# Two-block transformer on one core: a new order of work within a tile of the second attention, and a gate stage with more products on GpSimd and six silu buffers

## The chip, the cores and the metric

The kernel runs on one core of a Trainium2 chip. Time is the device time of one execution in microseconds; the kernel before took 663.49 us (median of three runs, 663.29 to 664.59). Engines are called TensorE (PE), VectorE (DVE), ScalarE (ACT), GpSimd (POOL) and SyncE (SP, which only launches transfers here). Each engine works through its own list in order and waits on semaphores.

## The reference, cut to what matters

```python
x = x + L0_xattn(layernorm(x), ctx, keep_mask)      # 1 head of 256, 77 keys
x = x + L0_ffn(layernorm(x))                        # sigmoid(r) * (relu(k)**2 @ Wv), token shift
x = x + L1_xattn(layernorm(x), ctx, ctx, add_mask)  # 16 heads of 64, 77 keys
x = x + L1_ffn(layernorm(x))                        # below

# L1_ffn: x 4 x 1024 x 256, hidden 704; fq(v, clip): round to int8 steps of sigmoid(clip) * max|v| / 127
gate = einsum(fq(x), wq(w_gate)); up = einsum(fq(x), wq(w_up))
out  = einsum(fq(silu(gate) * up), wq(w_down))      # the maxima go over the whole tensor
```

x has 4096 rows, 32 tiles of 128 rows by 256 columns.

## The kernel before, in words

All of x stays in SBUF. There are five parts: a prologue; a stage that runs first attention and first feed-forward tile by tile; the **second attention** (about 290 to 556 us); the **gate stage** (about 557 to 622 us), which makes silu(gate) * up and its maximum; and the down stage. Only the second attention and the gate stage are changed. All orders are written out by hand, engine by engine.

**Second attention.** `steps3` runs `step3(s)` for s = -2 to 36 on every engine. In step s tile s is at its softmax, tile s+2 at its layer norm (ln3), tile s-1 at the scaling of its probabilities (called i = s-1), and tile s-3 at the end (called j = s-3), where the attention output is added to x and the fourth layer norm (ln4) is made. The 16 heads go in three groups of 5, 5 and 6 heads (385, 385 and 462 columns), the probabilities in halves of 770 and 462 columns.

- TensorE: `scores(0)`, `scores(1)`, `scores(2)` of tile s, six matmuls and a mask matmul each, from the transposed x16 (`xT3`); then 30 matmuls of the attention output of tile s-2. One set of score banks for even and one for odd tiles.
- VectorE: `largest(q)` takes the maxima of a head group (L1192), `scale_largest` multiplies the five maxima of group 0 by a constant (L1199, 5 elements), `shift(q)` subtracts the maxima (L1207), `sums(q)` sums the exponentials (L1215), `reciprocals` (L1223). Besides: statistics and aggregates of ln3 and ln4 (L1033, L1038), their epsilons (L1242, L1260), x16's low part (L1229), the attention output's add to x (L1232), the largest |x| of a finished tile (L1267).
- ScalarE: `exps_by_head` makes the five heads of group 0 from the bank with sums (L802), `exps(1)` and `exps(2)` the others (L811); `high(e)` writes the f16 high part of the scaled probabilities of tile s-1 (L819); then xn3, x16's high part, xn4 (L833, L838, L844).
- GpSimd: after the reciprocal it scales it (L634), multiplies the probabilities of tile s-1 by it in place in two halves (`scale_probs`, L620), and makes the low parts (`low(e)`, L629) that are left over after `high(e)`. Three small operations make the reciprocal root and shift of both layer norms (L647, L651, L654).
- SyncE launches the transposes: x16 of tile s+1 (`transpose_x`, L509), then the high and low parts of tile s-1 (L498, L503).

Steps 3, 5 and 7 also find the scales of one weight matrix each (VectorE, L1153), steps 4, 6 and 8 make its integers (ScalarE, L781), and steps 5, 7, 9 and 6, 8, 10 widen and transpose it.

**Gate stage.** Eight groups of four tiles (512 columns), six chunks m of 128 hidden rows. TensorE makes gate and up of each chunk, two matmuls each, three banks for each in turn. ScalarE makes silu of the gate bank into `sil` (`silu`, L863). The product goes two ways: for even m VectorE multiplies the up bank by its scale and by `sil` (`even_chunk`, L1306); for odd m ScalarE first copies the scaled up bank to SBUF (`copy_up`, L869) and GpSimd multiplies (`odd_chunks`, L675). VectorE takes the maximum of each finished chunk (`largest_h`, L1311) and makes the integers of x for group g+2 (`quantise`, L1295), which GpSimd widens by a transfer (L669) and SyncE transposes (L530). `sil` has three buffers: silu m waits for the product of chunk m-3.

Of the kernel before, what the change touches and what calls it, by code (L numbers as in the profile page):

```python
# [32 lines left out]
def two_block_kernel(nc, x, ctx_in, keep_mask, add_mask, Wq0, bq0, Wk0, bk0, Wv0, bv0, Wo0, bo0,  # L33
# [22 lines left out]
    GW = GT * P  # L56
# [3 lines left out]
    GATE, UP = (1, 2, 6), (3, 4, 5)  # L60

# [7 lines left out]
    with ExitStack() as ctx:  # L69
# [220 lines left out]
        sil = wk(3 * GW).rearrange("p (u t) -> p u t", u=3)  # L290
# [12 lines left out]
        def sems(*names):  # L303
# [24 lines left out]
                  "h_even_ready", "h_odd_ready", "hmax_ready", "hmax_steps", "hmax_spread", "h_scale_steps",  # L328
# [91 lines left out]
        def h_done(g, m):  # L420


            return n4["h_odd_ready" if m % 2 else "h_even_ready"], g * (NI // 2) + m // 2 + 1
# [120 lines left out]
        def _(pool):  # L544
# [69 lines left out]
            def step3(s):  # L614
# [41 lines left out]
                if is_tile(i):  # L656
                    low(1)
# [13 lines left out]
            def odd_chunks(g):  # L671
                for m in range(1, NI, 2):
                    pool.wait_ge(n4["silu_ready"], NI * g + m + 1)
                    pool.wait_ge(n4["up_copied"], g * (NI // 2) + m // 2 + 1)
                    nc.gpsimd.tensor_tensor(hT[:, m, g * GW:(g + 1) * GW], sil[:, m % 3, :], up_copy[:, m // 2, :],  # L675
                                            ALU.mult).then_inc(n4["h_odd_ready"], 1)
                    if m == 1 and g + 2 < NG:
                        widen_x(g + 2)

            widen_x(1)  # L680
            for g in range(NG):
                odd_chunks(g)
# [9 lines left out]
        def _(act):  # L692
# [100 lines left out]
            def step3(s):  # L793
# [65 lines left out]
            def silu(g, m):  # L859
                act.wait_ge(n4["gate_done"], NI * g + m + 1)  # L860

                wait(act, *h_done(g, m - 3))
                nc.scalar.activation(sil[:, m % 3, :], banks[GATE[m % 3]][:, :], ACT.Silu,  # L863
                                     scale=sgx[:, m:m + 1]).then_inc(n4["silu_ready"], 1)

            def copy_up(g, m):
                act.wait_ge(n4["up_done"], NI * g + m + 1)
                wait(act, *h_done(g, m - NI))
                nc.scalar.activation(up_copy[:, m // 2, :], banks[UP[m % 3]][:, :], ACT.Copy, scale=sux[:, m:m + 1])\  # L869
# [12 lines left out]
            act.wait_ge(n4["x_scale_steps"], 2)  # L882
# [13 lines left out]
        def _(dve):  # L896
# [279 lines left out]
            def step3(s):  # L1176
# [48 lines left out]
                if is_tile(s + 2):  # L1225
                    stats(n, "ln3", s + 2, st3)
                if is_tile(s + 1):
                    dve.wait_ge(n["x16_high"], s + 2)
                    v.tensor_tensor(x16[:, 1, :], xn3, x16[:, 0, :], ALU.subtract).then_inc(n["x16_ready"], 1)  # L1229
# [4 lines left out]
                if is_tile(s + 2):  # L1234
                    wait(dve, n["ln3_shift"], s + 2)
                    moments(n, "ln3", s + 2, st3, mv3)
                if is_tile(s):
                    largest(0)
# [5 lines left out]
                if is_tile(s):  # L1244
                    scale_largest()
                if is_tile(j):
                    dve.wait_ge(n["x_after_attn3"], j + 1)
                    apart(dve)
                    stats(n, "ln4", j, st4)
                if is_tile(s):  # L1250
                    largest(1)
                if is_tile(j):
                    wait(dve, n["ln4_shift"], j)
                    moments(n, "ln4", j, st4, mv4)
                if is_tile(s):
                    shift(1)
                if is_tile(j):
                    dve.wait_ge(n["ln4_moments"], j + 1)
                    wait(dve, n["rstd34_ready"], s + 2)
                    v.tensor_scalar(ve34[:, 1:2], mv4[:, 1:2], EPS, None, ALU.add).then_inc(n["ln4_var_eps"], 1)  # L1260
                if is_tile(s):
# [40 lines left out]
            def even_chunk(g, m):  # L1302
# [4 lines left out]
                                       sil[:, m % 3, :], ALU.mult, ALU.mult).then_inc(n["h_even_ready"], 1)  # L1307
# [22 lines left out]
            for g in range(NG):  # L1330
                hidden(g, g + 2 < NG)
            largest_h(NG - 1, NI - 1)
# [37 lines left out]
        def _(pe):  # L1370
# [239 lines left out]
```

## Time and profile before

| | |
|---|---|
| time, median of 3 runs | 663.49 us (663.29 to 664.59) |
| the profiled execution | 663.29 us, span 661.4 us |
| busy over the span | PE 554.0, PEld 399.9, DVE 502.2, ACT 361.0, POOL 358.7 us |
| tiles of the second attention | 7.50 to 7.53 us from reciprocal to reciprocal in the last 22 intervals, 7.31 to 9.99 in the first nine |
| second attention, from the first reciprocal's end (301.85) to the last's (541.58) | 239.7 us |
| gate stage, per group | 6.78 us |
| granted TensorE clock | 0.947 over the span |

How to read it: the span is one execution on the core, and the time adds what lies around it. Busy time is summed over an engine's instructions; neighbouring instructions of an engine overlap a little, so the distance from start to start is what one costs.

### The profile page before, as it was taken

What the parts mean: (1) busy time and instruction counts of PE and PEld (TensorE: products, weight loads), DVE (VectorE), ACT (ScalarE), POOL (GpSimd) and SP (SyncE); (2) the same over time, 40 slices, a digit from 0 to 9 for tenths busy, and PEclk for the clock granted to TensorE, in tenths of its full rate; (3) what the DMA queues carried; (4) which work ended last, traced back from release to release, by engine and by line L of the source; (5) the groups of instructions that cost most, each with busy time, mean ns of one, the idle gap of its engine ahead of it and who ended that gap; (6) DMA issues with size and microseconds to landing.
All of it is one profiled execution on the core that took longest, in us unless ns stands there. A gap on an engine that the chain in (4) does not pass through costs nothing. (4 is left out here: it accounts for less than half of the span.)

```text
span 661.4 us, 12295 instructions
## 1 busy us (share of the span) xinstructions
PE 554.0 (84%) x3492; PEld 399.9 (60%) x3492; DVE 502.2 (76%) x1454; ACT 361.0 (55%) x952; POOL 358.7 (54%) x520
## 2 busy tenths in 40 slices
PE   3874999999999999957898899999999974888396
PEld 2654877777778787834565666666666653323174
DVE  3585878878887887738888878888888864699666
ACT  1211343343334334336677877777777762687692
POOL 2011443443344345326777988888888882365431
PEclk9956999999999999969999999999999998899779
DMA  8900000000000000052566865565555742432098
GB/s 279 348 23 0 2 1 1 0 0 0 0 0 0 0 0 2 1 148 56 97 119 135 154 120 105 115 116 98 97 104 114 113 87 47 85 81 67 16 325 296
DMA packets 134473, 55.46 MB, mean 84 GB/s; under 512 B 117214, under 2 KB 130069, under 8 KB 134421
## 3 DMA queue, kind: packets, MB, share of 16 engines
q1 hardware_dynamic: 129573, 45.36, 31.4%
q0 software_dynamic: 3744, 9.31, 4.1%
q8 instruction: 23, 0.38, 0.2%
q10 hardware_dynamic: 1104, 0.17, 0.1%
q14 instruction: 29, 0.24, 0.1%
HBM read 12.88 MB, written 4.19 MB: 26 GB/s over the span
## 5 line engine op out<-in xcount | busy, mean ns | idle before, releaser
L1372 PE MATMUL bank<-arena,work 128*128 128x256 f16 (+2 forms) x1536 | 228.5, 302 | 34.3 <-DMA work<-work 34.1
L1372 PEld LDWEIGHTS bank<-arena,work 128*128 128x128 f16 x1536 | 149.1, 99 | 101.9 <-issue 18.8
L1372 PE MATMUL bank<-work 128*128 128x256 f32 (+5 forms) x704 | 136.1, 338 | 11.3 <-POOL work L588 8.4
L565 POOL TENSOR_TENSOR small<-small 128x1 f32<-128x1 f32 x64 | 35.1, 549 | 158.0 <-DVE small L1044 158.0
L1372 PEld LDWEIGHTS bank<-work 128*128 128x128 f32 (+1 forms) x704 | 100.0, 197 | 28.5 <-issue 9.8
L629 POOL TENSOR_TENSOR work<-work 128x770 f16<-128x770 f32 x64 | 86.9, 1357 | 2.5 <-ACT work L819 1.3
L620 POOL TENSOR_TENSOR work<-work,small 128x770 f32<-128x770 f32 x64 | 77.6, 1231 | 2.7
L819 ACT ACTIVATE work<-work 128x770 f16<-128x770 f32 x64 | 46.0, 719 | 52.3 <-POOL work L620 52.1
L802 ACT ACTIVATE work<-bank,small 128x77 f32<-128x77 f32 x160 | 63.7, 409 | 8.4 <-DVE small L1199 8.4
L1215 DVE TENSOR_REDUCE small<-work 128x5 f32<-128x385 f32 x64 | 37.7, 589 | 31.2 <-ACT work L811 31.1
L1192 DVE TENSOR_REDUCE small<-bank 128x5 f32<-128x385 f32 (+1 forms) x96 | 54.1, 564 | 3.2 <-PE bank L1372 3.2
L1033 DVE BATCH_NORM_STATS2 small<-x_sb 128x6 f32<-128x256 f32 (+1 forms) x128 | 52.1, 407 | 1.1 <-ACT arena L711 0.4
L1372 PE MATMUL bank<-work,arena 128*128 128x154 f32 (+3 forms) x272 | 47.9, 303 | 0.6 <-ACT work L711 0.6
L737 ACT ACTIVATE work<-bank 128x256 f32<-128x256 f32 x32 | 12.3, 384 | 63.1 <-PE bank L1372 63.1
L675 POOL TENSOR_TENSOR arena<-work 128x512 f32<-128x512 f32 x24 | 30.1, 1266 | 26.5 <-ACT work L869 26.5
L1372 PEld LDWEIGHTS bank<-work,arena 128*128 128x128 f32 x272 | 40.4, 201 | 2.9 <-issue 1.4
L863 ACT ACTIVATE work<-bank,small 128x512 f32<-128x512 f32 x48 | 32.0, 686 | 18.5 <-POOL arena L675 9.9
L1207 DVE TENSOR_TENSOR work<-bank,small 128x385 f32<-128x385 f32 x64 | 38.4, 600 | 4.3 <-DVE small L1192 0.5
L1102 DVE SCALAR_TENSOR_TENSOR arena<-bank,small,arena 128x308 f32 (+1 forms) x32 | 17.2, 539 | 31.8 <-ACT arena L760 31.8
L811 ACT ACTIVATE work<-work,small 128x385 f32<-128x385 f32 x64 | 38.1, 650 | 1.5 <-DVE work L1207 1.5
L1048 DVE TENSOR_SCALAR work<-x_sb,small 128x256 f32 (+1 forms) x64 | 32.9, 513 | 5.5 <-POOL small L565 2.0
L1114 DVE SCALAR_TENSOR_TENSOR work<-work,small 128x128 f32<-128x128 f32 x128 | 36.3, 346 | 0.0
(163 smaller groups left out, 1018.1 us busy)
## 6 DMA issues: line engine op xcount, KB each, us to landing
work<-work POOLq DMA_DIRECT2D x16, 384.0 KB, 4.3
x_sb<-in_x SPq DMA_DIRECT2D x4, 1024.0 KB, 12.1
out_x<-x_sb SPq DMA_DIRECT2D x8, 512.0 KB, 4.3
work<-work POOLq DMA_DIRECT2D x7, 256.0 KB, 2.3
work<-work SPq DMA_TRANSPOSE x104, 3.5
xn<-xn POOLq DMA_DIRECT2D x3, 384.0 KB, 3.5
arena<-in_L_xattn_Wk SPq DMA_DIRECT2D x1, 1024.0 KB, 9.7
arena<-in_L_xattn_Wq SPq DMA_DIRECT2D x1, 1024.0 KB, 11.4
```

The costliest lines, as they stand in the source:

```text
L565: nc.gpsimd.tensor_tensor(rs, ve, neghalf, ALU.pow).then_inc(n[tag + "_rstd"], 1)
L620: nc.gpsimd.tensor_tensor(part, part, rec3s[:, h0:h0 + nh].unsqueeze(2).to_broadcast([P, nh, L]), ALU.mult).then_inc(n["probs3_ready"], 1)
L629: nc.gpsimd.tensor_tensor(P16[i % 2][:, 1, cols_], es[i % 2][:, cols_], P16[i % 2][:, 0, cols_], ALU.subtract).then_inc(n["P16_ready"], 1)
L802: last = nc.scalar.activation(es[s % 2][:, h * L:(h + 1) * L], banks[3 * (s % 2)][:, h * L:(h + 1) * L], ACT.Exp, scale=unscale[:, 0:1], b ...
L811: nc.scalar.activation(part, part, ACT.Exp, scale=unscale[:, 0:1]).then_inc(n["exp3_done"], 1)
L819: nc.scalar.activation(P16[i % 2][:, 0, cols_], es[i % 2][:, cols_], ACT.Copy).then_inc(n["P16_high"], 1)
L1033: v.bn_stats(st, tile(i)).then_inc(n[tag + "_stats"], 1)
L1114: last = v.scalar_tensor_tensor(dst[:, c, :], dx[:, c, :], mu[:, c:c + 1], xT2[:, c, 0:P], ALU.mult, ALU.add)
L1192: v.tensor_reduce(mx3[:, h0:h0 + nh] if q else nmx, banks[3 * (s % 2) + q][:, 0:nh * L] .rearrange("p (h k) -> p h k", h=nh), AX.X, ALU.ma ...
L1207: v.tensor_tensor(es[s % 2][:, h0 * L:(h0 + nh) * L].rearrange("p (h k) -> p h k", h=nh), banks[3 * (s % 2) + q][:, 0:nh * L].rearrange("p ...
L1215: v.tensor_reduce(sum3[:, h0:h0 + nh], es[s % 2][:, h0 * L:(h0 + nh) * L] .rearrange("p (h k) -> p h k", h=nh), AX.X, ALU.add).then_inc(n[ ...
L1372: return nc.tensor.matmul(o_, l, r, start=start, stop=stop)
```

## The change

In the second attention, within a step:

- ScalarE: exps_by_head, high(0), exps(1), high(1), exps(2), where it was high(0), exps_by_head, high(1), exps(1), exps(2).
- VectorE: largest(0) and scale_largest come first; then the attention output's add, the statistics, aggregates and epsilons of both layer norms; largest(1), shift(1); x16's low part; and from largest(2) on as before.
- GpSimd: low(0) follows the three small layer norm operations, ahead of low(1); it was ahead of them.

In the gate stage chunks 1, 2, 4 and 5 are multiplied by GpSimd, 0 and 3 by VectorE. `sil` has six buffers, one for each m; the three new ones lie in the first 1536 columns of xn4 and are used once the integers of groups 0 and 1 are made. `up_copy` stays at three buffers, used in turn. TensorE's waits for an up bank follow who reads it. VectorE takes the maxima of chunks 4 and 5 in the next group.

```diff
+    SIL = 6
+    BY_POOL, BY_VECTOR = (1, 2, 4, 5), (0, 3)
...
-        sil = wk(3 * GW).rearrange("p (u t) -> p u t", u=3)
+        freed = xn4[:, :, :].rearrange("p t c -> p (t c)")
+        sil = [wk(GW) for _ in range(3)] + [freed[:, u * GW:(u + 1) * GW] for u in range(SIL - 3)]
...
@@ GpSimd, step3 @@
                     scale_probs(0)
                     scale_probs(1)
-                    low(0)
...
                 if is_tile(i):
+                    low(0)
                     low(1)
...
-            def odd_chunks(g):
-                for m in range(1, NI, 2):
+            def pool_chunks(g):
+                for u, m in enumerate(BY_POOL):
+                    k = g * len(BY_POOL) + u
                     pool.wait_ge(n4["silu_ready"], NI * g + m + 1)
-                    pool.wait_ge(n4["up_copied"], g * (NI // 2) + m // 2 + 1)
+                    pool.wait_ge(n4["up_copied"], k + 1)
...
@@ ScalarE, step3 @@
+                if is_tile(s):
+                    exps_by_head()
                 if is_tile(i):
                     high(0)
                 if is_tile(s):
-                    exps_by_head()
+                    exps(1)
                 if is_tile(i):
                     high(1)
                 if is_tile(s):
-                    exps(1)
                     exps(2)
...
@@ ScalarE, gate stage @@
             def silu(g, m):
                 act.wait_ge(n4["gate_done"], NI * g + m + 1)
-                wait(act, *h_done(g, m - 3))
+                if g == 0 and m == 3:
+                    act.wait_ge(n4["x_integers"], 2)
+                if g:
+                    act.wait_ge(*h_done(g - 1, m))
...
             def copy_up(g, m):
+                k = g * len(BY_POOL) + BY_POOL.index(m)
                 act.wait_ge(n4["up_done"], NI * g + m + 1)
-                wait(act, *h_done(g, m - NI))
+                wait(act, n4["h_pool_ready"], k - 2)
...
             def silus(g):
-                for m in range(3):
+                for m in range(NI):
                     silu(g, m)
-                copy_up(g, 1)
-                silu(g, 3)
-                silu(g, 4)
-                copy_up(g, 3)
-                silu(g, 5)
-                copy_up(g, 5)
+                    if m in BY_POOL:
+                        copy_up(g, m)
...
@@ VectorE, step3: the order, waits left out @@
-                stats(ln3); x16 low; attention output's add; moments(ln3)
-                largest(0); ln3 epsilon; scale_largest(); stats(ln4)
-                largest(1); moments(ln4); shift(1); ln4 epsilon
+                largest(0); scale_largest(); attention output's add
+                stats(ln3); stats(ln4); moments(ln3); moments(ln4); ln3 epsilon; ln4 epsilon
+                largest(1); shift(1); x16 low
                 largest(2); shift(2); sums(1)
                 largest |x| of tile s-4; sums(2); reciprocals()
...
@@ VectorE, gate stage @@
             def hidden(g, more):
-                even_chunk(g, 0)
+                vector_chunk(g, 0)
                 if more:
                     quantise(g + 2)
-                if not isinstance(g, int) or g:
+                if g:
+                    largest_h(g - 1, NI - 2)
                     largest_h(g - 1, NI - 1)
-                even_chunk(g, 2)
-                for m in range(3):
-                    largest_h(g, m)
-                even_chunk(g, 4)
-                for m in range(3, NI - 1):
-                    largest_h(g, m)
+                largest_h(g, 0)
+                largest_h(g, 1)
+                vector_chunk(g, 3)
+                largest_h(g, 2)
+                largest_h(g, 3)
...
@@ TensorE, gate_up @@
-                    if m % 2:
-                        wait(pe, *h_done(g, m - 3))
-                    else:
-                        wait(pe, n["up_copied"], h_done(g, m - 3)[1])
+                    if g or m >= 3:
+                        t, was = (g, m - 3) if m >= 3 else (g - 1, m + NI - 3)
+                        if was in BY_POOL:
+                            pe.wait_ge(n["up_copied"], t * len(BY_POOL) + BY_POOL.index(was) + 1)
+                        else:
+                            pe.wait_ge(*h_done(t, was))
```

## Rows read from the trace of the kernel before

**Rows 1.** Busy time by stretch: from:to, length, then each engine, clock, DMA share, GB/s.

```profile
303.00:556.00 253.00, 224.38 (x1594) 154.40 (x1594) 205.14 (x562) 186.34 (x543) 209.75 (x257) 0.99 0.58 109
563.60:622.50 58.90, 47.15 (x192) 16.78 (x192) 49.49 (x78) 44.09 (x72) 33.36 (x30) 0.96 0.27 59
```

**Rows 2.** Order of time, VectorE, one tile: start, duration, instruction [idle before, releaser].

```profile
451.06 0.25 DVE L1223 RECIPROCAL small<-small 128x16 f32<-128x16 f32 x1
451.23 0.37 DVE L1033 BATCH_NORM_STATS2 small<-x_sb 128x6 f32<-128x256 f32 x1
451.52 0.40 DVE L1229 TENSOR_TENSOR work<-work 128x256 f16<-128x256 f32 x1
451.84 0.48 DVE L1232 SCALAR_TENSOR_TENSOR x_sb<-bank,small,x_sb 128x256 f32<-128x256 f32 x1
452.23 0.17 DVE L1038 BATCH_NORM_AGGREGATE small<-small 128x2 f32<-128x6 f32 x1
452.32 0.53 DVE L1192 TENSOR_REDUCE small<-bank 128x5 f32<-128x385 f32 x1
452.76 0.15 DVE L1242 TENSOR_SCALAR small<-small 128x1 f32<-128x1 f32 x1
452.88 0.40 DVE L1199 TENSOR_SCALAR small<-small 128x5 f32<-128x5 f32 x1
...
454.72 0.63 DVE L1192 TENSOR_REDUCE small<-bank 128x6 f32<-128x462 f32 x1
455.45 0.64 DVE L1207 TENSOR_TENSOR work<-bank,small 128x462 f32<-128x462 f32 x1
457.13 0.56 DVE L1215 TENSOR_REDUCE small<-work 128x5 f32<-128x385 f32 x1 [1.04 <-ACT work L811]
...
458.59 0.25 DVE L1223 RECIPROCAL small<-small 128x16 f32<-128x16 f32 x1
```

**Rows 3.** Order of time, ScalarE, high(0) in the same tile.

```profile
453.29 0.85 ACT L819 ACTIVATE work<-work 128x770 f16<-128x770 f32 x1 [1.71 <-POOL work L620]
```

**Rows 4.** Order of time, GpSimd, reciprocal's scaling and first multiply in this tile.

```profile
451.41 0.26 POOL L634 TENSOR_SCALAR small<-small 128x16 f32<-128x16 f32 x1 [0.78 <-DVE small L1223]
451.75 1.51 POOL L620 TENSOR_TENSOR work<-work,small 128x770 f32<-128x770 f32 x1
```

**Rows 5.** All instructions of L1199: duration ns min/median/max, first and last start.

```profile
L1199 DVE TENSOR_SCALAR small<-small x32: 231/403/1131, 295.8 to 534.9; 128x5 f32<-128x5 f32 x32
```

**Rows 6.** Order of time, VectorE, an x16 low part with an idle SyncE queue.

```profile
318.84 0.73 DVE L1229 TENSOR_TENSOR work<-work 128x256 f16<-128x256 f32 x1
```

**Rows 7.** Order of time, SyncE, the launch of its transpose.

```profile
319.60 1.19 SPq L509 DMA_TRANSPOSE work<-work  x1
```

**Rows 8.** Order of time, TensorE, the scores(0) that this transpose releases.

```profile
322.10 1.16 PE L1372 MATMUL bank<-arena,work 128*128 128x385 f16 x6 [0.69 <-DMA work<-work]
323.09 0.33 PE L1372 MATMUL bank<-mask,ones 128*128 128x385 bf16 x1
```

**Rows 9.** All x16 transposes from 396 to 528 us; time from launch to landing.

```profile
L509 SPq DMA_TRANSPOSE work<-work x18: 1190/1350/1397, 399.4 to 527.7; - x18
...
DMA to landing us min/median/max: 2.6/2.7/4.5
```

**Rows 10.** Order of time, ScalarE, one group of the gate stage.

```profile
584.01 0.69 ACT L863 ACTIVATE work<-bank,small 128x512 f32<-128x512 f32 x1 [0.93 <-POOL arena L675]
584.60 0.68 ACT L869 ACTIVATE work<-bank,small 128x512 f32<-128x512 f32 x1
585.17 0.69 ACT L863 ACTIVATE work<-bank,small 128x512 f32<-128x512 f32 x1
...
586.79 1.92 ACT L863 ACTIVATE work<-bank,small 128x512 f32<-128x512 f32 x3 [0.36 <-POOL arena L675]
...
590.79 0.69 ACT L863 ACTIVATE work<-bank,small 128x512 f32<-128x512 f32 x1 [0.93 <-POOL arena L675]
```

**Rows 11.** Order of time, GpSimd, the gate stage.

```profile
585.43 2.50 POOL L675 TENSOR_TENSOR arena<-work 128x512 f32<-128x512 f32 x2 [0.98 <-ACT work L869]
...
590.64 0.59 POOL L669 DMA_DIRECT2D work<-work  x1
```

More of the change, by code:

```diff
@@ L327, in two_block_kernel @@
                   "xqT_ready_0", "xqT_ready_1", "gate_done", "up_done", "silu_ready", "up_copied",
-                  "h_even_ready", "h_odd_ready", "hmax_ready", "hmax_steps", "hmax_spread", "h_scale_steps",
+                  "h_pool_ready", "h_vector_ready", "hmax_ready", "hmax_steps", "hmax_spread", "h_scale_steps",
                   "h_integers", "h_widened_00", "h_widened_01", "h_widened_10", "h_widened_11",
@@ L420, in h_done @@
         def h_done(g, m):
-            return n4["h_odd_ready" if m % 2 else "h_even_ready"], g * (NI // 2) + m // 2 + 1
+            if m < 0:
+                g, m = g - 1, m + NI
+            by = BY_POOL if m in BY_POOL else BY_VECTOR
+            return n4["h_pool_ready" if by is BY_POOL else "h_vector_ready"], g * len(by) + by.index(m) + 1
         def xqT_ready(g):
@@ L669, in widen_x @@
                 nc.gpsimd.dma_start(qb[g % 2], q8[g % 2]).then_inc(x_widened(g)[0], 16)
[L671 to L672 removed]
+            def pool_chunks(g):
+                for u, m in enumerate(BY_POOL):
+                    k = g * len(BY_POOL) + u
                     pool.wait_ge(n4["silu_ready"], NI * g + m + 1)
[L674 to L676 removed]
+                    pool.wait_ge(n4["up_copied"], k + 1)
+                    nc.gpsimd.tensor_tensor(hT[:, m, g * GW:(g + 1) * GW], sil[m], up_copy[:, k % 3, :],
+                                            ALU.mult).then_inc(n4["h_pool_ready"], 1)
                     if m == 1 and g + 2 < NG:
@@ L681, in _ @@
             for g in range(NG):
-                odd_chunks(g)
+                pool_chunks(g)
             for g in range(NG):
@@ L1223, in reciprocals @@
                     v.reciprocal(rec3, sum3).then_inc(n["rec3_ready"], 1)
[L1225 to L1229, printed above, removed]
+                if is_tile(s):
+                    largest(0)
+                    scale_largest()
                 if is_tile(j):
@@ L1234, in step3 @@
                 if is_tile(s + 2):
+                    stats(n, "ln3", s + 2, st3)
+                if is_tile(j):
+                    dve.wait_ge(n["x_after_attn3"], j + 1)
+                    apart(dve)
+                    stats(n, "ln4", j, st4)
+                if is_tile(s + 2):
                     wait(dve, n["ln3_shift"], s + 2)
                     moments(n, "ln3", s + 2, st3, mv3)
-                if is_tile(s):
-                    largest(0)
+                if is_tile(j):
+                    wait(dve, n["ln4_shift"], j)
+                    moments(n, "ln4", j, st4, mv4)
                 if is_tile(s + 2):
@@ L1243, in step3 @@
                         .then_inc(n["ln3_var_eps"], 1)
[L1244 to L1256, printed above, removed]
                 if is_tile(j):
@@ L1260, in step3 @@
                     v.tensor_scalar(ve34[:, 1:2], mv4[:, 1:2], EPS, None, ALU.add).then_inc(n["ln4_var_eps"], 1)
+                if is_tile(s):
+                    largest(1)
+                    shift(1)
+                if is_tile(s + 1):
+                    dve.wait_ge(n["x16_high"], s + 2)
+                    v.tensor_tensor(x16[:, 1, :], xn3, x16[:, 0, :], ALU.subtract).then_inc(n["x16_ready"], 1)
                 if is_tile(s):
@@ L1300, in widen_first, with vector_chunk @@
                 v.tensor_copy(qb[0], q8[0]).then_inc(n["x_first_widened"], 1)
-            def even_chunk(g, m):
+            def vector_chunk(g, m):
                 k = NI * g + m
@@ L1306, in even_chunk @@
                 v.scalar_tensor_tensor(hT[:, m, bass.ds(g * GW, GW)], banks[UP[m % 3]][:, :], sux[:, m:m + 1],
-                                       sil[:, m % 3, :], ALU.mult, ALU.mult).then_inc(n["h_even_ready"], 1)
+                                       sil[m], ALU.mult, ALU.mult).then_inc(n["h_vector_ready"], 1)
             def largest_h(g, m):
@@ L1331, in _ @@
                 hidden(g, g + 2 < NG)
+            largest_h(NG - 1, NI - 2)
             largest_h(NG - 1, NI - 1)
```

5 lines of the change are left out of this document (2 added, 3 removed).

## The prediction

> **What bounds the kernel now.** I read the busy time by stage first. Over the second attention no engine is full: 224 us of TensorE, 205 of VectorE, 210 of GpSimd and 186 of ScalarE in 253 us; over the gate stage 47, 49, 33 and 44 in 59 [rows 1]. So each stage is held by a loop through engines, and the next view is one tile in order of time.
>
> VectorE's tile runs from reciprocal (451.06) to reciprocal (458.59): 7.53 us [rows 2]. In it there is one real wait: shift(2) starts at 455.45 and frees the engine 0.56 later, at 456.01, and sums(1) begins at 457.13, released by ScalarE. That is 1.12 us. ScalarE is late because its list begins with high(0), which waits 1.71 us for GpSimd's multiply [rows 3], and the multiply waits for VectorE's reciprocal [rows 4]. The loop is reciprocal, multiply, high(0), five exponentials, high(1), exps(1), exps(2), sums(2), reciprocal. The profiled execution took 663.29 us (span 661.4, 1.9 outside it); the median of the runs is 663.49, 0.2 above, and I carry that 0.2 over.
>
> **Second attention: what is removed.** ScalarE now does the exponentials of tile s ahead of high(0) of tile s-1, so the loop above is cut. If nothing took its place, the 1.12 us would be gained per tile, or about what TensorE leaves, since it is busy some 7 us of 7.5.
>
> **What takes its place.** Write R for the end of the reciprocal (451.31). The scaled maxima (L1199) end at 453.28, R + 1.97. They take 0.23 us at best, 0.40 in the middle and 1.13 at worst over 32 tiles [rows 5], and in this tile they end 0.02 us after GpSimd's first multiply does (451.75 + 1.51 = 453.26) [rows 2, 4]. I read this as the tiny product standing still until the multiply lets go of something. The multiply starts 0.44 us after R and will do so after the change, since nothing on GpSimd ahead of it is altered. So L1199 again ends at R + 1.97, provided that it asks after the multiply has begun.
>
> When does it ask? In the new order largest(0) is the first instruction of the tile and needs scores(0), which need the transposed x16 of the step before. x16 has moved from third place to behind shift(1). From the start of x16: 0.40 us of work, 0.03 to the launch, 2.50 to the first matmul (319.60 to 322.10), 1.32 to the end of the mask matmul (323.09 + 0.33), and 0.04 to VectorE (my estimate, a semaphore as elsewhere): 4.29 us [rows 6 to 8]. From largest(2) to the reciprocal's end it is 3.00 us without the wait (454.72 to 458.84, less 1.12), so from the start of x16 (0.32 more) and with 0.03 for a hand-over 3.35. So largest(0) starts at R - 3.35 + 4.29 = R + 0.94, L1199 asks 0.56 later, at R + 1.50, within the multiply, and waits to R + 1.97.
>
> Now the sum. In the tile shown 5.56 us pass from L1199's end (453.28) to the next reciprocal's end (458.84), of which 1.12 are the wait: 4.44 of work. Into this part the change moves the ln3 statistics (0.29, from start to start), x16 (0.32), the attention output's add (0.39), the ln3 aggregate (0.09) and its epsilon (0.12) [rows 2]: 1.21 us. Two neighbours now stand so close that they wait: the ln4 aggregate right behind its statistics and sums(2) right behind exps(2), some 0.2 together, estimated. New tile: 1.97 + 4.44 + 1.21 + 0.2 = 7.82 to 7.86, against 7.53. **+0.32 us per tile.** The wait that went was worth 1.12, and the work that had been done before and beside the blocked product is worth 1.21.
>
> Below this lies a second floor. If L1199 never had to wait, the x16 loop would rule: 4.29, then largest(0) and its product (0.56 + 0.23), then the 2.53 from the product's end to x16 (7.85 - 3.35 - 1.97) = 7.61. That is still 0.09 above today. GpSimd (low(0) moved behind the three small operations, so it waits for VectorE's epsilons but ends at about R + 7.6) and TensorE (224 us for 32 tiles, 7.0 each, now with a gap of nearly 1 us) lie inside 7.85. I price the gap on TensorE at nothing, since the clock granted over this stage is 0.99 with gaps in it too [rows 1]; a lower clock in it would lengthen the 1.32, and that ends in rival B.
>
> Of the 31 intervals 22 are plain: 22 x 0.32 = 7.0. The other nine hold the weight work; there L1199 comes later than the first multiply anyway, and I take +2. Sum +9.
>
> **The x16 transpose.** It is now on the path with 0.47 us of slack (R + 1.50 against R + 1.97). Its landing takes 2.7 us in the middle but up to 4.5 [rows 9]; asked launch by launch, 8 of these 18 take 3.5 or more. Before, the matmuls of the previous attention cover this, and no tile is longer for it. A landing of 4.1 instead of 2.5 now costs 1.6 - 0.47 = 1.1. The bounds are no such tile (0) and 8 of 18 of all (about 12 tiles, +13). A launch that stands alone on its queue, as the 2.50 one did, should be hit less: I take 5, +6. Stage: +15.
>
> **Gate stage.** The period of a group is 6.78 us (584.01 to 590.79), with ScalarE waiting 0.93 and 0.36 for GpSimd because a silu buffer is free only when the product three chunks back is done [rows 10]. Six buffers remove these waits. ScalarE then has ten instructions per group: silu to copy 0.59, copy to silu 0.57, silu to silu 0.61 (1.92 less 0.69, halved). Four, four and two of them: 2.36 + 2.28 + 1.22 = 5.86 us. GpSimd: four products at 1.25 (half of 2.50) and a launch of 0.59 = 5.6 [rows 11]; VectorE had 49 us in 8.7 periods of 6.78, 5.7 per group, and loses a product, 5.0 to 5.6 by how much of it overlaps; TensorE 47 in the same, 5.4. ScalarE is the bound, by little. Gain 0.92 per group, 7.4 for eight; the first group starts slow and the last ends as before, so I take **-7**. The quantising and its launch, and the transposes of xqT, stand more than a microsecond ahead of their use.
>
> A second collision could take part of this. VectorE's quantise is a scaling from and to SBUF like L1199. It can meet a product on GpSimd and wait up to 1.25, where VectorE has 0.25 of slack: up to 1.0 in six groups, 6 us; at best 0. In the order written it follows chunk 0's product, when GpSimd ends the previous group; I take 0.
>
> The Trainium skill ("SBUF — State Buffer", section "Who interferes with whom") says that VectorE, in a 2-port mode or with two SBUF inputs, and a reading GpSimd exclude each other for a whole instruction. The trace agrees for the product (0.23 alone, ending with the multiply otherwise). By that rule x16, with two SBUF inputs, would wait too; that is rival C.
>
> **Sum.** 663.5 + 9 + 6 - 7 = 671.5; I say **671**. Without a long landing it is 665, with twelve 679.
>
> **Rivals.**
> A, faster: the product is not held by the multiply (some other semaphore happens to end there). Then 7.61 rules: 22 x 0.09 = +2, less 7: 658.5, and a few more for late landings. For it: the cause is inferred from ends that coincide. Against: in 32 tiles it has three lengths, and all fit. It decides if L1199 lasts 0.23 in the new trace. 15%.
> B: L1199 asks after R + 1.97 in most tiles and falls under the second multiply, which ends near R + 2.87. The tile is then 0.9 longer, 8.75: 22 x 0.9 = +20 on the forecast, 691. It needs a normal landing of 2.95 or more; the ones alone on the queue took 2.5. 8%.
> C: x16 and quantise wait for GpSimd as well. One x16 took 0.73 instead of 0.40 [rows 6], so 0.33 x 22 = 7, and half of the 6 for quantise: 671 + 10 = 681. Against it: behind shift(1) GpSimd is at its small operations. 7%.
> D: the two stages cancel, because the landings are all short and the tile is 7.75: 663.5 + 7 - 7. 10%.
> The forecast has 60%, with its own range of 664 to 679.
>
> **How the numbers follow.** Within 0.2% (1.3 us) counts as no change, about what this measurement can tell. A and a small part of the low end make faster 0.17; D gives same 0.10; the rest of the forecast, B and C are slower, 0.73. The range of 8 in 10 leaves out B, part of C and the lower part of A: 660.5 to 682.
>
> **What would show it.** Tile period near 7.85 (right), 7.61 (A), 8.75 (B). L1199 starting about 1.5 us after the reciprocal and ending with the first multiply. TensorE idle about 1 us before scores(0), released by a DMA, where before it idled 0.4 before the attention matmuls. ScalarE idle before the exponentials, on L1199, and not before high(0). Single tiles of 9 us or more where the x16 transpose took over 4 us. In the gate stage a group of 5.9 us with ScalarE unbroken. I am wrong if the tile is under 7.5, or if largest(0) doesn't wait for TensorE.

## The result, and the profile after

The changed kernel takes 675.8 us (median of four runs, 675.2 to 677.8) against 663.4 (663.0 to 664.6): ratio 1.019, 95% interval 1.016 to 1.022. It is slower by 12.4 us; 671 was predicted. The profiled execution took 677.75, of which 675.9 are span.

Where the time went, in the two profiled executions, before and after:

| | before | after | |
|---|---|---|---|
| up to the end of the first reciprocal of the second attention | 301.85 | 303.54 | +1.7 |
| the next nine intervals from reciprocal to reciprocal | 74.2 | 78.8 | +4.6 |
| the last 22 intervals | 165.5 | 179.3 | +13.8 |
| last reciprocal to the first silu | 23.16 | 23.12 | 0 |
| gate stage, first silu to the last maximum | 57.8 | 51.7 | -6.1 |

I read no effect from the first row: in the profiled kernels of this text this point lies between 300.9 and 304.4, whatever their order, and in the kernel with the orders of before it lies at 301.85 and at 304.37 (maxima in PSUM, below). The down stage behind the last maximum is 0.6 longer. An interval bears the number of the tile whose reciprocal ends it, tiles counted from 0.

Busy time by stretch of the changed kernel, the second attention and the gate stage, answers [rows 1] (from:to, length; PE, PEld, DVE, ACT, POOL; clock, DMA share, GB/s):

```profile
305.30:561.60 256.30, 219.75 (x1545) 149.36 (x1543) 211.28 (x552) 186.41 (x537) 207.81 (x246) 0.99 0.55 103
584.70:634.00 49.30, 44.47 (x190) 18.28 (x188) 44.14 (x68) 47.24 (x80) 42.75 (x37) 0.95 0.32 70
```

In the attention the engines do about the same work in more time, at the same mean clock of 0.99; in the gate stage ScalarE is now busy for 47.24 of 49.30 us. One tile of it in order of time, all engines but for the rows left out (start, duration, instruction, idle before and releaser), answers [rows 2 to 4]:

```profile
464.25 1.16 PE L1377 MATMUL bank<-arena,work 128*128 128x385 f16 x6 [0.84 <-DMA work<-work]
...
464.42 0.25 DVE L1229 RECIPROCAL small<-small 128x16 f32<-128x16 f32 x1
...
465.13 2.39 POOL L625 TENSOR_TENSOR work<-work,small 128x770 f32<-128x770 f32 x2
...
465.61 0.56 DVE L1198 TENSOR_REDUCE small<-bank 128x5 f32<-128x385 f32 x1 [0.94 <-PE bank L1377]
466.20 0.43 DVE L1205 TENSOR_SCALAR small<-small 128x5 f32<-128x5 f32 x1
...
466.67 0.42 ACT L808 ACTIVATE work<-bank,small 128x77 f32<-128x77 f32 x1 [1.47 <-DVE small L1205]
...
469.23 0.42 DVE L1264 TENSOR_TENSOR work<-work 128x256 f16<-128x256 f32 x1
469.24 0.54 POOL L655 TENSOR_SCALAR small<-small 128x1 f32<-128x1 f32 x1
...
469.68 1.19 SPq L514 DMA_TRANSPOSE work<-work  x1
...
472.36 0.25 DVE L1229 RECIPROCAL small<-small 128x16 f32<-128x16 f32 x1
```

The reciprocal ends at R = 464.67. VectorE then idles 0.94 us for scores(0), which TensorE could start only when the x16 transpose had landed; largest(0) starts at R + 0.94, the small product (now L1205) at R + 1.53, and it ends at 466.63, 0.02 after the first of the two multiplies in the row of 465.13 (which takes 1.48). ScalarE's exponentials wait for it. The interval is 7.94 us. In the page's groups of instructions the new waits stand over the whole span, TensorE's for the transpose, VectorE's for TensorE and ScalarE's for the product:

```profile
L1377 PE MATMUL bank<-arena,work 128*128 128x256 f16 (+2 forms) x1536 | 232.5, 302 | 51.2 <-DMA work<-work 51.2
...
L808 ACT ACTIVATE work<-bank,small 128x77 f32<-128x77 f32 x160 | 64.3, 414 | 54.4 <-DVE small L1205 54.4
L1198 DVE TENSOR_REDUCE small<-bank 128x5 f32<-128x385 f32 (+1 forms) x96 | 55.6, 579 | 37.4 <-PE bank L1377 37.4
```

### The profile page after: what moved, and what is told of

It is laid out like the page before. It is cut to its first block, busy times and chain, and to the rows that moved or that the text cites. A ratio compares the mean times of both kernels' runs of the same rounds, so it can differ in the third digit from the quotient of the medians.

```text
span 675.9 us, 12308 instructions
## 1 busy us (share of the span) xinstructions
PE 554.5 (82%) x3492; PEld 402.7 (60%) x3492; DVE 507.9 (75%) x1446; ACT 367.9 (54%) x960; POOL 376.2 (56%) x528
## 4 chain that ended last, share of the span: by engine, by line
DVE 22%; DMA 13%; PE 9%; ACT 4%; issue 3%; POOL 2%; DVEq 1%; POOLq 0%
DMA work<-work 13%; PE bank L1377 9%; DVE small L1198 4%; DVE small L1039 3%; DVE work L1213 2%; DVE small L1315 2%; DVE small L1205 2%; DVE x_sb L1236 2%; ACT work L898 2%; DVE work L1264 1%; DVE arena L1310 1%; DVE small L1044 1%; DVE work L1299 1%; POOL work L634 1%; ACT xn L787 1%
## 5 line engine op out<-in xcount | busy, mean ns | idle before, releaser
L1377 PE MATMUL bank<-arena,work 128*128 128x256 f16 (+2 forms) x1536 | 232.5, 302 | 51.2 <-DMA work<-work 51.2
L634 POOL TENSOR_TENSOR work<-work 128x770 f16<-128x770 f32 x64 | 85.2, 1351 | 3.1 <-ACT work L825 3.1
L1198 DVE TENSOR_REDUCE small<-bank 128x5 f32<-128x385 f32 (+1 forms) x96 | 55.6, 579 | 37.4 <-PE bank L1377 37.4
L651 POOL TENSOR_TENSOR small<-small 128x2 f32<-128x2 f32 (+1 forms) x37 | 25.0, 675 | 50.4 <-DVE small L1258 39.0
L817 ACT ACTIVATE work<-work,small 128x385 f32<-128x385 f32 x64 | 41.6, 650 | 15.6 <-DVE work L1213 15.4
L743 ACT ACTIVATE work<-bank 128x256 f32<-128x256 f32 x32 | 12.3, 386 | 63.2 <-PE bank L1377 63.2
L738 ACT ACTIVATE work<-bank 128x256 f32<-128x256 f32 x32 | 12.3, 385 | 42.8 <-PE bank L1429 42.8
```

What stands on the lines that cost most here:

```text
L634: nc.gpsimd.tensor_tensor(P16[i % 2][:, 1, cols_], es[i % 2][:, cols_], P16[i % 2][:, 0, cols_], ALU.subtract).then_inc(n["P16_ready"], 1)
L817: nc.scalar.activation(part, part, ACT.Exp, scale=unscale[:, 0:1]).then_inc(n["exp3_done"], 1)
L1198: v.tensor_reduce(mx3[:, h0:h0 + nh] if q else nmx, banks[3 * (s % 2) + q][:, 0:nh * L] .rearrange("p (h k) -> p h k", h=nh), AX.X, ALU.ma ...
L1377: return nc.tensor.matmul(o_, l, r, start=start, stop=stop)
```

## The experiments

R is the end of the reciprocal of the tile before, "the product" the scaling of the five maxima (L1199 before, L1205 after), "plain interval" the median of the last 22 intervals.

| | us | against before | plain interval | nine | last 22 |
|---|---|---|---|---|---|
| before | 663.4 to 664.0 | | 7.52 | 74.2 | 165.5 |
| after | 675.8 | 1.019 | 7.94 | 78.8 | 179.3 |
| attention only | 684.2 | 1.033 | 7.95 | 78.3 | 179.7 |
| gate only | 656.9 | 0.990 | 7.52 | 74.2 | 165.5 |
| after, maxima in PSUM | 670.9 | 1.010 | 7.75 | 74.4 | 175.2 |
| after, x16 first | 663.6 | 1.000 | 7.79 | 75.5 | 170.1 |
| **both** | **644.7** | **0.973** | 6.95 | 71.9 | 154.6 |
| after, VectorE's order of before | 667.3 | 1.005 | 7.68 | 79.0 | 169.5 |
| the same, maxima in PSUM | 649.6 | 0.978 | 7.17 | 74.9 | 157.6 |
| before, maxima in PSUM | 663.3 | 0.999 | 7.53 | 73.4 | 165.6 |
| after, GpSimd's order of before | 692.8, one run | | 8.82 | 80.7 | 193.4 |
| after, constant factor | 674.6 | 1.015 | 7.95 | 78.2 | 180.8 |
| after, product one by one | 682.2 | 1.029 | 8.21 | 80.6 | 182.6 |
| after, 30 matmuls more | 677.9, one run | | 7.95 | 78.2 | 180.3 |

### The two halves of the change

`attention only` has the diff's parts in step3 of the three engines, `gate only` all the others.

> The three new orders of the second attention alone; the gate stage is the one of before. In the trace of the changed kernel the attention costs 20.3 us (first reciprocal 2.0 later, the 32 tiles 18.3 longer) and the gate stage gives back 6.1. If the two parts are independent, this kernel takes 663.4 + 20 = 683 to 684 us, tiles of 7.94 and a gate group of 6.78. Rival: the parts interact, since the gate stage's six silu buffers lie over a tensor of the attention and the program has another length: then the sum is off by 2 us or more.

> The gate stage's new split alone; the attention is the one of before. Independent parts: 663.4 - 6.1 = 657.3 us, a gate group of 5.9 us and attention tiles of 7.53; faster than both kernels. Rival, that the gate stage won only because it followed a slower attention: 661 or more.

684.2 (interval of the ratio 1.030 to 1.035) and 656.9 (0.988 to 0.992). Against the 664.0 that the kernel before took beside them this is +20.2 and -7.2, together +13.1, and +12.4 was measured for both. The parts are independent within 1 us. The gate stage's part is a gain by itself.

### Is the product held by the multiply, and by which operands?

```
-  v.tensor_reduce(mx3[...] if q else nmx, ...)
+  v.tensor_reduce(mx3[...] if q else banks[6 + j % 2][:, D:D + 5], ...)
-  v.tensor_scalar(nmu, nmx, unscale[:, 0:1], None, ALU.mult)
+  v.tensor_scalar(nmu, banks[6 + j % 2][:, D:D + 5], unscale[:, 0:1], None, ALU.mult)
```

> The changed kernel, but the five negated maxima of a tile are written to five spare PSUM columns and scaled from there, so that the small product no longer reads SBUF. Theory (the product is held for as long as GpSimd's first multiply runs, because both work on SBUF): the product lasts 0.2 to 0.25 us in every tile, the tile falls from 7.94 to 7.6 or 7.7, held by the x16 loop, and the time to 667 to 669. Rival (the product is held by something else that ends there, a semaphore, or whatever VectorE does beside a multiply): product still 0.43 in the middle, tile 7.94, 675.8.

All instructions of the product in the changed kernel, then in this one (count, ns min/median/max):

```profile
L1205 DVE TENSOR_SCALAR small<-small x32: 231/430/1159, 297.4 to 555.6; 128x5 f32<-128x5 f32 x32
```

```profile
L1205 DVE TENSOR_SCALAR small<-bank,small x32: 224/224/227, 298.6 to 547.8; 128x5 f32<-128x5 f32 x32
```

It starts at the same R + 1.53 and takes 0.22 us in all 32 tiles. So it had been held, and by its place in SBUF. The plain interval fell by 0.19 to 7.75, a little above the 7.6 to 7.7 expected, and the median of 670.9 lies above the 667 to 669 expected. In the profiled execution (668.2) the nine lost 4.4 us and the 22 lost 4.1. Not all of it is the edit's: in this execution TensorE's clock is never lowered in the attention, while in the changed kernel's it is in tiles 1 and 8 (below), some 0.9 us each. The five runs spread from 666.9 to 672.3, and the median is 4.9 lower. The late transposes (below) stay, and tile 16 is 9.32 here.

The same edit on the kernel before:

> The kernel before with the five maxima in PSUM and nothing else. There the product is held too (0.40 us in the middle), but VectorE has 1.12 us of slack behind it and ScalarE stands before high(0) for the multiply anyway. Theory: the product falls to 0.22 us, the tile stays at 7.53, 664 us, no change within 1.3 us. Rival (the held product was on the path before as well): tile 7.35, 660 or less.

663.3, ratio 0.999 (0.998 to 1.001). A held product that nobody waits for costs nothing that these runs can tell.

With the constant 0 for `unscale[:, 0:1]`, data and result still in SBUF:

> The changed kernel, but the small product multiplies by the constant 0 instead of by a number read from SBUF (the largest score is thereby left out of the exponentials' bias). Input and output stay in SBUF, five elements wide. In every trace the one-element epsilon operation, with constants only, keeps its 0.14 us while GpSimd multiplies, and the product does not. Theory P (what is held is an operation that takes its data and its factor both from SBUF): the product lasts 0.2 us, the tile falls to 7.74 as with the maxima in PSUM, 669 to 671. Rival Q (what is held is the multiplication of several elements from SBUF to SBUF, whatever its factor): product 0.43, tile 7.94, 675.8.

```profile
L1205 DVE TENSOR_SCALAR small<-small x32: 171/432/1189, 295.6 to 554.8; 128x5 f32<-128x5 f32 x32
```

Its shortest is 0.06 faster, but its middle is the same 0.43 and the interval 7.95. Rival Q holds: the factor is not what matters. (The epsilons that the expectation points to stand beside a multiply in the kernel before, but behind both in the changed one.) Then five products of one element:

```
-  v.tensor_scalar(nmu, nmx, unscale[:, 0:1], None, ALU.mult).then_inc(...)
+  for h in range(5):
+      last = v.tensor_scalar(nmu[:, h:h + 1], nmx[:, h:h + 1], unscale[:, 0:1], None, ALU.mult)
+  last.then_inc(...)
```

> The changed kernel with the product of five elements split into five products of one element each, same operands in SBUF. The one-element epsilon operations run beside GpSimd's multiply in 0.14 us in every trace. Theory W (an operation of one element is never held, one of several elements is): each product 0.14 to 0.23 us, started 0.06 to 0.15 apart, the last ends about R + 2.1 to 2.3 in spite of the multiply; the tile is 7.9 to 8.2, the time about 676 to 682. Rival V (every multiplication from SBUF to SBUF is held and only the epsilons are not, being additions): the first ends with the multiply, the others follow under or ahead of the second multiply, which costs 0.3 to 1.3 per tile: tile 8.2 to 9.2, 683 to 700.

```profile
L1206 DVE TENSOR_SCALAR small<-small x160: 201/204/216, 296.5 to 559.7; 128x1 f32<-128x1 f32 x160
```

Not one of 160 is held, though in plain tiles they run while the multiply does. Theory W holds, and in size nearly: the interval is 8.21 and the time 682.2, each at the upper edge of what was expected. So here the hold falls on a five-element scaling from SBUF to SBUF, whether its factor is read or constant, and not on one-element ones.

### What the place of x16 costs

x16's low part moves from behind shift(1) to the head of VectorE's step; nothing else.

> The changed kernel, but VectorE does x16 first in its step instead of behind the second shift. Theory: scores(0) are ready long before they are needed, so no long landing of the x16 transpose can reach the path and no product falls under the second multiply; the product still ends with the first multiply, R + 1.97, and 5.56 - 1.12 + 1.21 - 0.32 + 0.2 follow: tile 7.5. 22 x 0.4 = 9 less, 3.5 less for the four tiles of 8.85, a few more in the nine with weight work: 661 to 665. Rival (x16 costs VectorE the same wherever it stands, and the order of the rest sets the tile): tile 7.9, 675.

663.6 us, as expected, but by errors that cancelled, so the hit is luck: the interval is 7.79 and not 7.5, while the nine fell by 3.3, intervals 10 and 31 by 1.7 and 1.3, and no tile has a late transpose. A tile of it, VectorE and GpSimd:

```profile
494.58 0.25 DVE L1229 RECIPROCAL small<-small 128x16 f32<-128x16 f32 x1
...
494.85 0.43 DVE L1233 TENSOR_TENSOR work<-work 128x256 f16<-128x256 f32 x1
...
495.03 0.36 POOL L639 TENSOR_SCALAR small<-small 128x16 f32<-128x16 f32 x1
495.19 0.55 DVE L1198 TENSOR_REDUCE small<-bank 128x5 f32<-128x385 f32 x1
495.48 2.40 POOL L625 TENSOR_TENSOR work<-work,small 128x770 f32<-128x770 f32 x2
495.78 1.21 DVE L1205 TENSOR_SCALAR small<-small 128x5 f32<-128x5 f32 x1
```

VectorE never idles. But the multiply starts at R + 0.65 instead of R + 0.46: GpSimd's small operation ahead of it (L639) starts 0.08 later, behind the low product, and takes 0.36 instead of 0.26, beside x16. So the product ends at R + 2.16, 0.20 later, and it stands still for 0.98 of its 1.21. In interval 10 of this kernel it slipped in ahead of a late multiply, took 0.23, and the interval was 6.82.

### Both edits, the version that beats both kernels

> The changed kernel with both edits: VectorE does x16 first in its step, and the five maxima lie in PSUM. With x16 first alone the tile was 7.79, with the small product held for 0.97 of its 1.20 us; in the two tiles of that run in which it was not held (10 and 8) the interval was 6.82 and 7.08. Theory: the hold was the whole of it, so the tile becomes 6.9 to 7.1, where TensorE (7.0 us of work per tile) is the next bound: 22 x 0.75 = 16 less and a little in the nine others, 645 to 649 us, faster than every kernel so far. Rival (another chain is just below 7.79, GpSimd's late start of the multiply or ScalarE's own): tile 7.4 to 7.6, 655 to 660.

644.7 us, ratio 0.973 (0.970 to 0.975), and 6.95 per interval: the theory, at the lower edge of its 645 to 649. Busy time from 450 to 520 us:

```profile
450.00:520.00 70.00, 69.75 (x511) 49.56 (x510) 65.16 (x178) 58.95 (x171) 65.69 (x80) 1.00 0.63 114
```

TensorE is busy for 69.75 of 70 us. Taken from the changed kernel, the first edit alone gave 4.9 us, the second 12.2, and both 31.1, almost twice the sum: each alone leaves the other's loop in place. With both gone the plain interval is 0.57 shorter than in the kernel before. That is half of the 1.12 us of the wait that the new orders were to remove; TensorE is full before the rest can be had.

### VectorE's old order, GpSimd's old order

> The changed kernel with VectorE's order of before (statistics, x16, output add, aggregate, maxima, product ...), and the new orders of ScalarE and GpSimd kept. Theory: the product still ends with the first multiply, R + 1.97, and everything on ScalarE now follows it: from the first exponential to the reciprocal's end 5.6 us minus at most 0.2 of waits, so the tile is 7.4 to 7.55, and the wait of 1.12 us that the change was to remove is gone from VectorE's list but not from the loop: 655 to 658, the same as with the gate stage's change alone (656.9). Rival (the loop through GpSimd's multiply was the only one, and VectorE's new order was the whole loss): tile 7.0 to 7.1, 647.

667.3 us: neither what the theory said nor the rival. The interval is 7.68, slower than before. From high(0) of one tile to the exponentials of the next:

```profile
471.11 0.85 ACT L825 ACTIVATE work<-work 128x770 f16<-128x770 f32 x1
...
472.11 2.68 POOL L634 TENSOR_TENSOR work<-work 128x770 f16<-128x770 f32 x2
...
474.88 0.31 POOL L639 TENSOR_SCALAR small<-small 128x16 f32<-128x16 f32 x1
...
475.27 2.40 POOL L625 TENSOR_TENSOR work<-work,small 128x770 f32<-128x770 f32 x2
...
476.03 0.74 DVE L1205 TENSOR_SCALAR small<-small 128x5 f32<-128x5 f32 x1
...
476.81 0.42 ACT L808 ACTIVATE work<-bank,small 128x77 f32<-128x77 f32 x1 [1.87 <-DVE small L1205]
```

High(0) now follows the exponentials, so GpSimd's low products end at 474.79, 0.33 after the reciprocal (474.46), and the multiply starts at R + 0.81; the product, held by it, releases the exponentials only at its end. My expectation had kept the multiply at R + 0.44. To test this reading, the maxima were put in PSUM:

> VectorE's order of before, ScalarE's and GpSimd's new orders, and the maxima in PSUM. With the maxima in SBUF that kernel had tiles of 7.68, which I read as a loop of its own: product's end, five exponentials, high(0), GpSimd's two low products, the scaled reciprocals, first multiply (1.50), which holds the product to its end; 0.04 + 1.98 + 0.85 + 0.16 + 2.68 + 0.09 + 0.31 + 0.08 + 1.50 = 7.69. Theory: in PSUM the product no longer waits for the multiply's end, the loop is cut, and the tile falls to 7.1 to 7.3: about 667.3 - 22 x 0.5 - 1 = 655, range 652 to 657; no more than the gate stage's change alone by much. Rival (the product was not in that loop, GpSimd's list alone sets 7.68): 667, as with the maxima in SBUF.

649.6 us (ratio 0.975 to 0.982), below the 652 to 657 expected, and 7.17 per interval. The loop is cut; I had priced the interval right and the gain of the nine others too low (they fell by 4.1, not 1).

The order of GpSimd by itself:

> The changed kernel, but GpSimd does low(0) ahead of its three small operations, as before; the new orders of VectorE and ScalarE are kept. Theory: low(0) needs high(0), which now stands behind the five exponentials, so the small operations (inverse deviation and the two shifts) come 1.4 us and more later, xn3 and the x16 high part with them, and x16 waits on VectorE ahead of the second half of its step: tile 8.5 to 8.8, about 690 us. Rival (GpSimd has room, 210 us of 253, so its order is worth nothing): 676.

```profile
475.61 1.65 POOL L634 TENSOR_TENSOR work<-work 128x770 f16<-128x770 f32 x1 [2.05 <-ACT work L825]
477.21 0.72 POOL L652 TENSOR_TENSOR small<-small 128x2 f32<-128x2 f32 x1
```

692.8 us, as expected: low(0) waits 2.05 us for ScalarE, with the small operations behind it. The interval is 8.82. The detail was different: VectorE never waits for x16. GpSimd's second low product now ends after the reciprocal (479.56 against 478.64), so the multiply starts at R + 1.35 and the product takes 1.3 us. Once more it is the late multiply that the product hands on.

### Why single tiles are late

In the changed kernel four plain tiles (13, 16, 21, 22) have intervals of 8.83 to 8.86. In each the x16 transpose landed late, the product asked after the first multiply's end, and ended with the second. Asking for the DMA queues in narrow windows shows packets of two instruction queues: 16 KB on q8, one every 15 to 25 us in the attention, and 8 KB on q14. In tile 21, whose transpose was launched at 469.68, the queues from 470.2 to 470.8 held:

```profile
q8 instruction: 1, 0.02, 11.0%
```

> The changed kernel with 30 small matmuls more on TensorE ahead of the second attention (some 3 us, their result is not used), so that every later TensorE instruction stands 60 instructions further on in its program. In the changed kernel four plain tiles (13, 16, 21, 22) have late x16 transposes, and each has one packet of an instruction queue 0.6 to 2.1 us after the launch of the transpose: queue q8 in 16 and 21, q14 in 13 and 22. Theory I (the packet is the cause, and q8 carries TensorE's code): q8's packets come about 60/102 of a tile earlier, so 16 and 21 are no longer late; other tiles are (18 and 23 by my reckoning), again exactly those with a packet 0.6 to 2.1 us after the launch, while 13 and 22 stay. Rival (something else about these tiles, the data, addresses or the output): the same four.

q8's packets moved and q14's did not; tiles 16 and 21 are plain again (7.93, 7.94), 18 is late (9.78) with a q8 packet 0.94 us after its launch, 13 has got a second packet (9.75), 22 stays (8.85). Tile 23, which I had named too, is not late: its packet came 0.22 before the launch, not behind it.

Five kernels have this order and the product in SBUF (changed, attention only, constant factor, one by one, 30 matmuls more). Of their 105 transposes for tiles 10 to 30, 22 had an instruction packet that began 0.35 to 1.94 us after the launch, and these 22 are the late landings: 17 landed 0.80 to 1.73 us later than the middle of their kernel (2.46), and five, with one 8 KB packet 1.05 to 1.08 after the launch, 0.14 to 0.25. The other 83 landed within 0.10 of it. So the packets are shown as the cause, and q8 as carrying TensorE's code; why the small packet costs 0.2 at 1.06 us and 0.8 at 1.81 to 1.94 stays open. In the kernel before, all eight landings of 3.5 to 4.5 us among the 18 of [rows 9] had such a packet 1.2 to 2.4 us after the launch, and two of the ten others; there the attention matmuls covered them.

A late landing alone makes a tile of 8.83 to 9.23 us. The worst three, 10.26 (tile 16 with the constant factor), 9.78 and 9.75 (tiles 18 and 13 with 30 matmuls more), have a second cause: TensorE waits for the landing, and then runs at its lower clock. In tile 18:

```profile
448.63 2.04 PE L1377 MATMUL bank<-arena,work 128*128 128x385 f16 x6 [2.03 <-DMA work<-work]
```

The six matmuls of scores(0) take 2.04 us instead of the 1.16 of tile 20 above. The clock granted from 448.60 to 450.60 is 0.54, so it was at 1.2 and not 2.4 GHz for nearly all of these 2 us; before it fell, TensorE had idled for 2.03 us. In the other two it had idled for 2.30 and 2.52. In tile 16 of `attention only` it idled for 2.23 and the clock stayed at 1.00. What decides between the two is not shown.

## Why the prediction was right, and where it was off

**The hold.** Right: the product ended with the multiply in the new order, at R + 1.96 (R + 1.97 predicted). Its 0.43 in the middle, its 0.22 in PSUM, and the 19 us by which this edit improved the kernel with x16 first show the cause, which the prediction could only infer from coinciding ends. Rival A was near with its floor (7.61 predicted without the hold, 7.75 measured) and wrong about the hold. The Trainium skill ("SBUF — State Buffer", section "Who interferes with whom") says that a tensor_scalar in a 2-port mode and GpSimd exclude each other for a whole instruction, and that an instruction of VectorE with at most one SBUF input outside such a mode does not meet GpSimd. The runs agree: 0.43 us with data and result in SBUF, 0.22 with the data in PSUM.

**When it asks.** Right to 0.03: largest(0) at R + 0.94, the product at R + 1.53 against 1.50. The x16 loop of 4.29, put together from rows of other tiles, took 4.32 from the start of x16 to largest(0) of the next tile; it was the best part of the working.

**The rest of the tile.** From the product's end to the next reciprocal's end 5.85 was predicted and 5.98 measured. The term that was too small is the 0.2 for neighbours that now wait for each other: 0.33 was measured. More than half of it is a pair that the prediction didn't name. Shift(1) now stands right behind largest(1), whose result it needs, and starts 0.65 us after it; before, the ln4 aggregate stood between them and started 0.46 after largest(1). The two tiles, changed kernel and kernel before:

```profile
468.11 0.55 DVE L1198 TENSOR_REDUCE small<-bank 128x5 f32<-128x385 f32 x1
468.76 0.56 DVE L1213 TENSOR_TENSOR work<-bank,small 128x385 f32<-128x385 f32 x1
```

```profile
453.53 0.54 DVE L1192 TENSOR_REDUCE small<-bank 128x5 f32<-128x385 f32 x1
453.99 0.17 DVE L1038 BATCH_NORM_AGGREGATE small<-small 128x2 f32<-128x6 f32 x1
```

The terms as written add up to 7.82, not to the 7.85 that was carried on. Interval 7.94 instead of 7.85; over 22, +2.

**Late transposes.** Mechanism right, count and size a little high: four plain tiles by 0.9, not five by 1.1, so 3.6 instead of 6. Rival B's price (a fall under the second multiply) came true in these four and in no plain tile otherwise. Four others (10, 12, 17, 26) are 0.2 to 0.6 longer without a late transpose, 1.5 together, which the sum did not have. In interval 10 the multiply is late (R + 1.06) and the product ends with it at R + 2.57, the same hold, and with the maxima in PSUM this interval is plain; 12, 17 and 26 I did not follow. The 22 intervals together: +13.8 against 13. That they come so close is in part luck: +2.2 for the plain intervals, -2.4 for the late tiles, +1.5 for these four and -0.5 for the last two.

**The first nine.** This is the largest error of the attention: +2 predicted, +4.6 measured. The step said that the product comes behind the first multiply there anyway. That holds for the three tiles with row scales (3, 5, 7: -0.3 together), but not for those between, in the kernel before neither: in its tiles 4, 6 and 8 the product ended at R + 1.97, as in the plain tiles. Now it took 1.16 in tile 6 (+1.2 us) and ended 0.95 behind the first multiply in tile 8 (+2.0). The prediction also priced the gap on TensorE at nothing. That held for the last 22 intervals, but in tiles 1 (+0.9) and 8 of this execution scores(0) ran at the lower clock, 1.2 GHz. Tile 8, and the busy time of the stretch with the granted clock (0.50), columns as above:

```profile
364.50 2.11 PE L1377 MATMUL bank<-arena,work 128*128 128x385 f16 x6 [2.83 <-DMA work<-work]
...
364.40:366.90 2.50, 2.40 (x8) 1.18 (x9) 0.47 (x2) 0.95 (x3) 2.33 (x4) 0.50 0.99 225
```

In the kernel `attention only` tile 8 has the same idle time of 2.82 us before scores(0) and a clock of 1.00; its six matmuls take 1.15 and its interval is 8.56 instead of 9.48. So of the +2.0 of tile 8 the hold is worth 1.0 and the clock 0.9. With the maxima in PSUM, where the clock did not fall, the nine cost 74.4, about as before.

**The gate stage.** -7 predicted, -6.1 measured. ScalarE runs without a long wait:

```profile
604.33 1.54 ACT L873 ACTIVATE work<-bank,small 128x512 f32<-128x512 f32 x2
605.76 0.68 ACT L880 ACTIVATE work<-bank,small 128x512 f32<-128x512 f32 x1
...
609.75 0.74 ACT L880 ACTIVATE work<-bank,small 128x512 f32<-128x512 f32 x1
610.32 1.51 ACT L873 ACTIVATE work<-bank,small 128x512 f32<-128x512 f32 x2
```

5.99 us per group instead of 5.86: eight of the ten spacings are 0.57, as short as any in [rows 10], but the pair of silus that opens a group takes 1.43 to the copy. The collision of the quantising with GpSimd was rightly priced at zero, though it happens: its eight instructions take 0.74 to 1.12 us, where in the kernel before they took 0.74 to 0.76, and ScalarE does not wait for them.

**Rival C.** The mechanism exists, but not where it was put. In a plain tile x16 keeps its 0.42, and it is GpSimd that gives way: L655 above takes 0.54 beside it, and the like L658 behind it 0.26. Once, in the kernel with VectorE's old order, x16 asked 0.05 us after the multiply had begun:

```profile
373.43 1.71 DVE L1235 TENSOR_TENSOR work<-work 128x256 f16<-128x256 f32 x1
```

The first of the two multiplies had begun at 373.38; x16 ended at 375.14, some 1.3 us later than alone.

The sum of the prediction, 671.5, lies 4.3 us under the median. In the profiled execution the nine account for 2.6 of it, the 22 for 0.8 and the gate stage for 0.9; the 1.7 ahead of the attention is about what this execution (677.75) has above the median. Most of what was off made the kernel slower than predicted; the late transposes, priced 2.4 too high, and the last two intervals went the other way.

## What to carry to other kernels

When a wait is cut out of a loop, write down the next loop with its times, and look in it for an operation that is tiny and yet long in its middle: here 0.2 us of work, stretched to up to 1.2 by another engine, decided whether the order with x16 first came out even with the kernel before (663.6) or 19 us ahead of it (644.7). Look for an edit of each loop before judging the order: either of the two alone looked like a partial repair, together they left TensorE as the bound. And a transfer that loses its cover brings back every stray delay that it always had, and at times a lower TensorE clock with it.

## What the chip did that I had not expected

- The hold falls on a scaling of 5 elements and not on one of 1 (160 of 160 at 0.20 us), with the same operands in SBUF.
- GpSimd's two multiplies are one instruction behind the other, yet a product that waits for the first gets in between: it ends 0.02 to 0.03 us after the first's end, not the second's.
- The one-element operation of GpSimd takes 0.54 instead of 0.26 beside a VectorE subtraction with two SBUF inputs, so who is first holds the other.
- After idle stretches of the same length TensorE's clock fell in one execution and not in another: 2.83 and 2.82 us before tile 8, with a clock of 0.50 and of 1.00 behind them.
- One 8 or 16 KB packet of instructions can delay a DMA transpose by 0.8 us and more, and where it falls depends on how many instructions stand ahead: 30 matmuls more moved the slow tiles from 16 and 21 to 18, and 13 from 8.83 to 9.75.
